# Expert projections as fp16 part products, counting products later in step 11, position bias transfers in the next block

**Profile.** How to read it: one execution, slowest core, us unless ns; L and a number is a source line. 1 busy time by engine, 2 the same in 40 slices (tenths; PEclk the granted TensorE clock), 3 DMA queues, 4 the chain that set the end, 5 groups by cost and what they waited for, 6 DMA issues and landing times. The chain is left out here.

```text
span 4179.6 us, 180937 instructions
## 1 busy us (share of the span) xinstructions
PE 3793.9 (91%) x76068; PEld 2618.1 (63%) x76068; DVE 2983.3 (71%) x14310; ACT 1775.9 (42%) x6271; POOL 329.1 (8%) x621
## 2 busy tenths in 40 slices
PE   4999557999999999999999999999999999999885
PEld 3777444666666666666666666666666666666553
DVE  2677655777777777777777777777777777777645
ACT  1111323444444444444444444444444444444434
POOL 1211000000000000000000000000000000000034
PEclk9889878999999999999999999999999999999998
DMA  2011479000000000000000000000000000000223
GB/s 68 21 40 43 162 125 62 3 6 6 6 6 6 6 6 6 6 6 6 6 6 6 6 6 6 6 6 6 6 6 6 6 6 6 6 6 5 62 56 97
DMA packets 153886, 94.68 MB, mean 23 GB/s; under 512 B 51749, under 2 KB 144677, under 8 KB 153093
## 3 DMA queue, kind: packets, MB, share of 16 engines
q1 hardware_dynamic: 148548, 73.97, 9.0%
q0 software_dynamic: 4544, 9.35, 0.7%
HBM read 49.82 MB, written 33.46 MB: 20 GB/s over the span
## 5 line engine op out<-in xcount | busy, mean ns | idle before, releaser
L1149 PE MATMUL psum<-room,h_parts 128*32 128x384 f16 x65536 | 2854.6, 329 | 76.5 <-DVE h_parts L1278 38.9
L1149 PEld LDWEIGHTS psum<-room,h_parts 128*32 128x32 f16 x65536 | 1870.9, 97 | 966.3 <-DVE h_parts L1278 269.9
L1240 DVE STREAM_TRANSPOSE turned<-psum 128x128 f32<-128x128 f32 x1024 | 311.6, 304 | 670.1 <-PE psum L1149 669.9
L1342 ACT ACTIVATE r_by<-gates 128x32 f32<-128x32 f32 x1024 | 255.0, 249 | 1020.1 <-DVE gates L1219 1020.1
L1266 DVE TENSOR_TENSOR_SCAN state<-w_by,h_terms 128x128 f32<-128x128 f32 x1024 | 435.2, 425 | 141.5 <-ACT h_terms L1348 2.3
L1351 ACT ACTIVATE h_parts<-state 128x32 f16<-128x32 f32 x1024 | 282.8, 276 | 503.3 <-DVE state L1266 503.3
L841 DVE CUSTOM_DVE_ANT_0 products<-routes 128x128 f32<-128x128 f32 x1855 | 479.9, 271 | 3.7 <-PEq L1090 1.9
L1258 DVE TENSOR_TENSOR_SCAN pre_n<-r_by,n_terms 128x96 f32<-128x96 f32 x1024 | 366.6, 358 | 24.2 <-ACT r_by L1342 4.1
L1219 DVE TENSOR_TENSOR gates<-turned 128x32 f32<-128x32 f32 x2048 | 365.7, 179 | 0.0
L1250 DVE STREAM_TRANSPOSE n_terms<-psum 128x128 f32<-128x128 f32 x1024 | 333.5, 326 | 0.0
L1348 ACT ACTIVATE h_terms<-pre_n 128x32 f32<-128x32 f32 x1024 | 270.0, 264 | 122.0 <-DVE pre_n L1258 5.2
(11 more groups left out here) (225 smaller groups left out, 2789.7 us busy)
## 6 DMA issues: line engine op xcount, KB each, us to landing
xs_room<-in_L_ffn_gru_w_hh_dram SPq DMA_DIRECT2D x16, 1536.0 KB, 6.9
pairs_scratch<-zero_row SPq DMA_DIRECT2D x1, 17280.0 KB, 111.9
room<-pairs_scratch SPq DMA_DIRECT2D x78, 64.5 KB, 1.8
bias_win<-xn_scratch SPq DMA_DIRECT2D x64, 64.0 KB, 2.4
room<-outs_scratch SPq DMA_DIRECT2D x32, 128.0 KB, 2.4
room<-in_L_attn_x_dram SPq DMA_DIRECT2D x8, 256.0 KB, 5.3
x_scratch<-room SPq DMA_DIRECT2D x8, 256.0 KB
xn_scratch<-room SPq DMA_DIRECT2D x8, 256.0 KB, 2.3
```

What stands on the lines that cost most here:

```text
L1149: last = nc.tensor.matmul(psum[32 * j:32 * j + 32, bank_of(k, half), 0:3 * P], h_parts[:, q, c, :], w_hh_s[:, s, half, 4 * c + j, :, :].re ...
L1240: nc.vector.transpose(turned[:, half, 0, :], gate_bank(k, half, 0)).then_inc(r_turned[half], 1)
```

**Starting point.**

| | us |
|---|---|
| three runs before | 4159.2, 4165.3, 4179.0 (median 4165.3) |
| the profiled execution | 4181.4, of which the span from first to last instruction is 4179.6 |
| busy in the span | PE 3793.9 (91%), PEld 2618.1 (63%), DVE 2983.3 (71%), ACT 1775.9 (42%), POOL 329.1 (8%) |
| blocks 1 and 2 | 0 to 44.0, 44.0 to 478.0 |
| blocks 3 and 4 | 478.0 to 530.6, 530.6 to 559.8 |
| block 5, the recurrence | 559.8 to 3890.2 |
| block 6 | 3890.2 to 4179.6 |

**Task.**

```python
# x: (8, 512, 128). First a neighbourhood attention with a position bias rpb, added back to x.
attn = einsum('bhld,bhlkd->bhlk', q, kg) + rpb[:, bidx]        # 13 neighbours, 16 heads
x = x + layernorm(attention(layernorm(x)))
# Then a mixture of 8 experts whose routing comes from a GRU over the 512 tokens.
h0 = hs.mean(axis=1) @ ctx_w.T + ctx_b                          # hs = layernorm(x)
for t in range(512): h = gru(h, hs[:, t])                       # h: (8, 1024)
routing = l2norm(h.reshape(B, S, 8, 128))
expr = (hs @ expr_w.T).reshape(B, S, 8, 128)                    # expert projections
scores = (1 - cosine(expr, routing)) * (1 + penalty)            # top 2 of 8 experts are taken
out = mixture_of_chosen_mlps(hs, scores) + shared_mlp(hs)
x = x + layernorm(out)
```

**Patch.** Three things. The expert projections become sums of fp16 part products: `exprT` is scaled by a power of two and split into two fp16 parts, which lie where `ctxT` was; `x_tile` holds the two fp16 parts of the tokens, taken from `x_parts`; and a call of `expr_products(e)` multiplies one token part with both weight parts of a pair of experts, two products of 256 columns. The scales are undone in ACT's copies. The scale needs a maximum over the partitions in block 3, and the split one ACT and one DVE instruction in block 4. The counting products move from ahead of step 11's state products to behind them. The sixteen transfers of the position bias move from the end of block 1 to the start of block 2, ahead of the GRU weights.

```diff
@@ block 1, sync @@
-                for t in range(TPS):
-                    lo, hi = (NS if t == 0 else 0), (P - NS if t == TPS - 1 else P)
-                    sp.dma_start(bias_win[lo:hi, t, :, :],
-                                 bass.AP(tensor=rpb.tensor, offset=NS, ap=[[0, hi - lo], [2 * K - 1, HEADS], [1, K]])
-                                 ).then_inc(bias_in, 16)
-                for n in range(NS):
-                    for row, t, col in ((n, 0, 2 * NS - n), (P - NS + n, TPS - 1, NS - 1 - n)):
-                        sp.dma_start(bias_win[row:row + 1, t, :, :], rpb[:, col:col + K].unsqueeze(0)).then_inc(bias_in, 16)
                 sp.wait_ge(in_ready, 16 * (3 + B))
@@ block 2, sync @@
+                for t in range(TPS):
+                    lo, hi = (NS if t == 0 else 0), (P - NS if t == TPS - 1 else P)
+                    sp.dma_start(bias_win[lo:hi, t, :, :],
...
                 for g in range(3):
                     sp.dma_start(raw[1][:, g * G:(g + 1) * G].rearrange("p (m k) -> p m k", k=C),
@@ block 3 @@
+            @block.gpsimd
+            def _(pool):
+                pool.wait_ge(e_topped, 1)
+                nc.gpsimd.partition_all_reduce(e_all[:, :], e_top[:, :], P, RMAX).then_inc(e_reduced, 1)
             @block.vector
             def _(dve):
+                nc.vector.tensor_reduce(e_top[:, :], exprT[:, :], axis=AX_X, op=ALU.max, apply_absolute_value=True).then_inc(e_topped, 1)
...
+                dve.wait_ge(e_reduced, 1)
+                nc.vector.tensor_scalar(e_all[:, :], e_all[:, :], 2.0 ** -100, None, ALU.max)
+                dve.drain()
+                nc.vector.tensor_scalar(e_exp[:, :], e_all[:, :].bitcast(U32), 0x7F800000, None, ALU.bitwise_and)
+                dve.drain()
+                nc.vector.tensor_scalar(e_scale[:, :], e_exp[:, :], -1.0, float(268 << 23), ALU.mult, ALU.add)
+                nc.vector.tensor_scalar(e_unscale[:, :], e_exp[:, :], float(14 << 23), None, ALU.subtract)
@@ definitions @@
-        x_tile = sb("x_tile", [P, P])
+        x_tile = sb("x_tile", [P, 2, P], F16)
+        expr_parts = ctxT[:, :].bitcast(F16).rearrange("p (s d) -> p s d", s=2)
         def expr_products(e):
-            return nc.tensor.matmul(psum[:, 6 + e // 4, (e % 4) * P:(e % 4 + 1) * P], x_tile[:, :],
-                                    exprT[:, e * P:(e + 1) * P], start=True, stop=True)
+            pair, s = e // 2, e % 2
+            for w in range(2):
+                last = nc.tensor.matmul(psum[:, 6 + pair // 2, pair % 2 * 2 * P:(pair % 2 + 1) * 2 * P], x_tile[:, s, :],
+                                        expr_parts[:, w, pair * 2 * P:(pair + 1) * 2 * P],
+                                        start=(s == 0 and w == 0), stop=(s == 1 and w == 1))
+            return last
...
-                last = nc.scalar.copy(routes[:, 1, 4 * h:4 * h + 4, :].rearrange("p e d -> p (e d)"), psum[:, 6 + h, :])
+                last = nc.scalar.activation(routes[:, 1, 4 * h:4 * h + 4, :].rearrange("p e d -> p (e d)"), psum[:, 6 + h, :],
+                                            ACT.Copy, scale=expr_unscale[:, 0:1])
@@ block 4 @@
-                nc.gpsimd.memset(x_tile[:, :], 0.0)
+                nc.gpsimd.memset(x_tile[:, :, :], 0.0)
+                nc.gpsimd.tensor_copy(ident_16[:, 1, :], ident[:, :])
+                nc.gpsimd.tensor_scalar(ident_16[:, 0, :], ident[:, :], -1.0, None, ALU.mult)
...
                 nc.gpsimd.memset(w_by[:, :, :, 1], 1.0).then_inc(cleared, 1)
-                nc.gpsimd.tensor_copy(ident_16[:, 1, :], ident[:, :])
-                nc.gpsimd.tensor_scalar(ident_16[:, 0, :], ident[:, :], -1.0, None, ALU.mult)
...
             @block.scalar
             def _(act):
+                act.wait_ge(h0_ps, 1)
+                nc.scalar.activation(expr_parts[:, 0, :], exprT[:, :], ACT.Copy, scale=e_scale_f[:, 0:1]).then_inc(expr_high, 1)
...
+                nc.vector.tensor_tensor(expr_unscale[:, :], e_unscale[:, :].bitcast(F32), h_unscale_f, ALU.mult)
...
+                dve.wait_ge(expr_high, 1)
+                nc.vector.scalar_tensor_tensor(expr_parts[:, 1, :], exprT[:, :], e_scale_f[:, 0:1], expr_parts[:, 0, :],
+                                               ALU.mult, ALU.subtract)
...
-                for e in range(NEXP):
-                    expr_products(e)
+                for pair in range(NEXP // 2):
+                    nc.tensor.matmul(psum[:, 6 + pair // 2, pair % 2 * 2 * P:(pair % 2 + 1) * 2 * P], x_tile[:, 0, :],
+                                     ident_16[:, :, :].rearrange("p s k -> p (s k)"), start=True, stop=True)
@@ block 5, POOL, k == 2 @@
-                        nc.gpsimd.tensor_copy(x_tile[:, :], xn2T[:, bass.ds(n * P, P)]).then_inc(tile_staged, 1)
+                        here = x_parts[:, bass.ds(n * SP_T, SP_T), :]
+                        nc.gpsimd.tensor_copy(x_tile[:, 0, :].rearrange("p (t b) -> p t b", b=B), here[:, :, B:2 * B])
+                        nc.gpsimd.tensor_scalar(x_tile[:, 1, :].rearrange("p (t b) -> p t b", b=B), here[:, :, 0:B],
+                                                -1.0, None, ALU.mult).then_inc(tile_staged, 1)
@@ block 5, PE @@
                         token_share(k + 1, 1)
-                        if k == 11 and n >= 2:
-                            pe.wait_ge(wrap_read, n + 2)
-                            count_pairs(pe, n - 2)
...
                     state_share(k, 0, range(HALF, CH)).then_inc(gates_ps[0], 1)
                     state_share(k, 1, range(EARLY, CH)).then_inc(gates_ps[1], 1)
+                    if k == 11 and n >= 2:
+                        pe.wait_ge(wrap_read, n + 2)
+                        count_pairs(pe, n - 2)
```

More of the change, by code:

```diff
@@ L122, in sandwich @@
         unscale = sb("unscale", [P, 1])
+        e_top = sb("e_top", [P, 1])
+        e_all = sb("e_all", [P, 1])
+        e_exp = sb("e_exp", [P, 1], U32)
+        e_scale = sb("e_scale", [P, 1], U32)
+        e_unscale = sb("e_unscale", [P, 1], U32)
+        e_scale_f = e_scale[:, :].bitcast(F32)
+        expr_unscale = sb("expr_unscale", [P, 1])
         in_ready = sem("in_ready")
@@ L346, in _ @@
             def _(sp):
+                for t in range(TPS):
+                    lo, hi = (NS if t == 0 else 0), (P - NS if t == TPS - 1 else P)
+                    sp.dma_start(bias_win[lo:hi, t, :, :],
+                                 bass.AP(tensor=rpb.tensor, offset=NS, ap=[[0, hi - lo], [2 * K - 1, HEADS], [1, K]])
+                                 ).then_inc(bias_in, 16)
+                for n in range(NS):
+                    for row, t, col in ((n, 0, 2 * NS - n), (P - NS + n, TPS - 1, NS - 1 - n)):
+                        sp.dma_start(bias_win[row:row + 1, t, :, :], rpb[:, col:col + K].unsqueeze(0)).then_inc(bias_in, 16)
                 for g in range(3):
@@ L630, in sandwich @@
         rec_lo = sem("rec_lo")
+        e_topped = sem("e_topped")
+        e_reduced = sem("e_reduced")
+        expr_high = sem("expr_high")
         def ih_place(g, h):
```

**Forecast.** The ordinary step was taken as bound by the chain over DVE and ACT, not PE. Terms -75.6 - 17.6 + 0 + 2.1 - 26.0 = -117.1 us, from 4165.3, gave 4048 us; range 4024 to 4080.

**Effect.** Faster: a run takes 2.8% less time than it did.

The changed kernel takes 4057.4 us (median of 4 runs, 4037.2 to 4067.3) against 4172.2 for the kernel before on the same chip (4 runs, 4159.2 to 4180.4): a ratio of 0.972, 95% interval 0.967 to 0.977. The gain of the medians is 114.8 us, where the sum gave 117.1. The forecast was 4048 (4048.2 unrounded), and 4057.4 is 9.2 above that: 6.9 of it because the kernel before came out at 4172.2 with its fourth run instead of 4165.3, 2.3 because the gain was that much smaller. The interval of the ratio is 96 to 136 us of gain, so that the two agree within 2.3 us is in part luck.

What follows compares the result with a forecast made beforehand.

Steps and rivals of the forecast that it cites:

- Bound: Recurrence: half 0's products, DVE and ACT, new state set the ordinary step of 6.15 us; the expert projection sits in PE's slack.
- Counting products: Step 11: removing the wait gains 75.6 us over 30 tiles; 12 long tiles regain the clock, 17.6 us.
- The 8 tiles near 102.1: Recurrence: left as they are, 0.4 us each; 3.5 us more gain if that went too.
- Expert projections: Recurrence's even steps: two fp16 products replace one fp32; taken as 0, bounds +15 and -26 us.
- The rule that spoke against the change: Recurrence, step 2: POOL's SBUF reads would block two-input DVE instructions by 0.3 to 0.6 us, up to 19 us in sum.
- rival (d): Recurrence: POOL's longer reads block DVE, or PE's products exceed the slack; +15 to +19 us, 4063 to 4067; chance 0.08.
- Bias: Start: block 2 begins at 18.0 us, gaining 26.0; bias add at 53.4, released by PE, margin 1.5 to 3.5.
- rival (c): Block 2: line 422 waits for the late bias, at worst all 26 us; 4053 to 4074; chance 0.09.
- Block 4: Preparation: DVE's split and one small instruction add 1.4 us; earlier `ident_16` delays `cleared` by under 1 us, costing 0.
- Block 3: Preparation: four small DVE instructions with two drains at the block's end add 0.7 us.
- a slow stretch in block 2: Block 2: PE at half clock for 37 us loses about 16 us; moving the block can give one more or less.
- the 99.6: Recurrence: line 844 should come at intervals of 99.2 to 99.6 us in all tiles from 1 on.

Runs made afterwards that it cites:

- e10: Changed kernel with six extra unread fp16 products of 256 columns ahead of the pair in four of a tile's eight even steps; 4120.6 us (one run).
- e4: Kernel before, with 22 x 4 unread products filling PE's stall ahead of the counting products' wait, order kept; 4161.4 us, ratio 0.995.
- e1: Kernel before, with only the counting products moved behind step 11's state products; 4071.0 us, ratio 0.975.
- e3: Kernel before, with only the fp16 expert projections and their preparation, neither of the two moves; 4176.7 us, ratio 1.000.
- e5: Changed kernel with the sixteen bias transfers of block 2 behind the four weight loads instead of ahead of them; 4090.1 us (one run).
- e6: Changed kernel with POOL's clearing and other preparation for the recurrence moved from block 4 to block 3; 4058.8 us.
- e2: Kernel before, with only the position bias transfers moved to the start of block 2; 4139.5 us, ratio 0.990.
- e9: Changed kernel with two extra unread fp16 products of 256 columns ahead of the pair in four of a tile's eight even steps; 4050.9 us (one run).
- e7: Changed kernel with the 17 MB zeroing of `pairs_scratch` moved from block 5 to block 2 in eight pieces, its tags left in place; 4030.1 us.

**Why the prediction was right, and where not.**

**Bound.** The reading that the ordinary step is set by the chain over DVE and ACT, and that the projection sits in slack, was right. The changed kernel shows the slack growing from 0.16 to 0.34 us with the step unchanged, and e10 shows where it ends.

**Counting products.** Predicted -75.6 for the stall and -17.6 for the clock, -93.2 together. In the 29 intervals 89.3 us went, and 2.3 in tile 31, behind the last marker; tiles 0 and 1 gave 3.2 of it back. e4 splits the two terms as the prediction did. The 8 tiles near 102.1 that I meant to leave as they are lost their 0.4 too in all but two cases (about 2.4 us more gain), and that came with the fp16 form and not with the count, as e1 keeps eight such tiles. Against it stands the 0.06 to 0.1 us a tile of the fp16 form (2 to 3 us). The two nearly cancel.

**Expert projections.** Predicted 0 with bounds of -26 and +15; e3 gives 1.000, and the tiles give at most +0.1 us x 30 = +3. The term was right and its bounds were wider than needed. The price of the pair was estimated at 0.55 us end to end and less when overlapped: it is 0.39, with a mean of 280 ns for one product. POOL's two instructions take 367 and 595 ns, in sum 0.96 us, a little over the 0.6 to 0.9 predicted. ACT's scaled copies have a mean of 684 ns. Where the 0.06 to 0.1 us come from was not found: the ordinary step is 6.16 where it was 6.15, which over 16 steps would be it, but that is at the trace's resolution.

**The rule that spoke against the change**, rival (d), is not seen in the recurrence. While POOL reads for `x_tile` from 1488.66 to 1489.61, DVE's additions with two SBUF inputs run at their usual 0.17 us:

```profile
1488.66 0.37 POOL L1170 COPY x_tile<-xs_room 128x128 f16<-128x128 f16 x1 [12.92 <-PE psum L851]
1489.01 0.60 POOL L1171 TENSOR_SCALAR x_tile<-xs_room 128x128 f16<-128x128 f16 x1
```

```profile
1488.69 0.17 DVE L1258 TENSOR_TENSOR gates<-turned 128x32 f32<-128x32 f32 x1
...
1489.02 0.17 DVE L1258 TENSOR_TENSOR gates<-turned 128x32 f32<-128x32 f32 x1
```

The same holds for the whole recurrence: of the DVE instructions of line 1258 in the changed kernel 93 overlap with one of POOL's two, and they take 0.17 to 0.19 us, the mean of all being 0.18. By the Trainium skill (page "SBUF — State Buffer", section "Who interferes with whom") one of the two would have been held in full; this trace does not agree, for this pair of instructions.

**Bias.** Start of block 2, start of the add and its releaser were right. The margin was put at 1.5 to 3.5 us, from issue times of block 1 and a landing of 2 to 4 us. It is 5.0: the sixteen issues took 28.9 us and not 29.8, and the last transfer lands 1.5 us after its issue (e5). The doubt in rival (c), that the issue times come from another place, was the right doubt: behind the weight loads the four large ones take half as long again.

**Block 4.** The size was right (+1.5 for +1.4), one step of its reasoning was not. I wrote that the earlier `ident_16` delays `cleared` by less than 1 us, ahead of h0's products, and costs 0. In truth POOL sets this stretch: DVE waits for its all-reduce before (2.62 us in the earlier trace rows) and after (5.40). DVE, POOL and PE in block 4 of the changed kernel:

```profile
499.54 0.17 DVE L916 TENSOR_SCALAR x_mean<-x_mean 128x8 f32<-128x8 f32 x1
...
506.27 0.25 POOL L900 MEMSET w_by<- 128x64 f32 x1
...
506.63 0.27 DVE L921 TENSOR_TENSOR h_terms<-psum,ctx_bias 128x64 f32<-128x64 f32 x1 [6.93 <-POOL w_by L900]
...
512.23 0.38 POOL L902 PARTITION_ALL_REDUCE h_all<-w_top  x1 [5.71 <-issue]
512.64 0.15 DVE L929 TENSOR_SCALAR h_all<-h_all 128x1 f32<-128x1 f32 x1 [5.40 <-POOL h_all L902]
```

and of the kernel before, with line 885 in the place of 916:

```profile
538.25 5.96 DVE L885 TENSOR_SCALAR x_mean<-x_mean 128x8 f32<-128x8 f32 x1
```

`cleared` did arrive late on DVE (of the 6.93 us of waiting the last 3.2, behind the end of PE's products for h0), but the all-reduce starts 5.7 us after POOL's last ordinary instruction whatever DVE does (5.97 before): 20.2 us into the block now, 20.0 before. The other 1.3 us are DVE's split, line 949 at 1.28, as predicted. POOL's queue shows what stands in these 5.7 us without a name in the timeline:

```profile
L902 POOLq MODIFY_POOL_CONFIG  x2: 7/7/7, 506.6 to 506.7; - x2
```

In the ten kernels that clear in block 4 the all-reduce starts 5.4 to 5.9 us behind these two instructions of its own line, and the iota at the block's start 6.6 to 7.3 us behind a like pair. In e6 the pair runs at 509.1, and the time is over before the input is there. e6 shows what the stretch costs when POOL has done its clearing earlier:

```profile
520.46 0.38 POOL L902 PARTITION_ALL_REDUCE h_all<-w_top  x1 [11.57 <-DVE w_top L924]
```

**Block 3** was +2.1 for +0.7. The four small instructions are there (491.01 to 491.67). The rest is not resolved: over all kernels run here block 3 takes 52.6 to 58.5 us, so 1.4 us of difference says nothing.

**The profiled execution against the median.** I wrote that a slow stretch in block 2 costs about 16 us and that one more or less comes with the place. That was right in kind: the long stretches at 1.2 GHz, 37 us each, number none in e1 (block 2 takes 406.3 us), one in the changed kernel and in e2, e3 and e9 (418 to 420), two in the kernel before, e4, e6 and e10 (433 to 434), three in e5 (453.7, of which 3.8 are its late bias). One costs 12 to 16 us. The one of the changed kernel, windows of PE as above:

```profile
208.00:245.00 37.00, 37.00 (x141) 0.51 0.03 7
```

This is the -14.4 of block 2 in the table, and more than the 10.9 us between the profiled gain (125.7) and that of the medians (114.8). It is not a part of the change: e3, which leaves block 2 as it was, has one stretch as well, and one profiled execution of each kernel cannot say how often each count occurs. For the other runs only the mean granted clock is on record, and it goes the same way: the shortest run of the changed kernel (4037.2 us) had 0.975, the longest (4067.3) 0.967. What decides their number stays open.

**Tile 0** is 2.4 us longer (155.3 for 152.8), tile 1 0.8 longer (99.94 for 99.15), and I predicted nothing for either; tile 1 is also over the 99.6 that I had named as the most. With the large transfer running beside them, intervals of tile 0 were 148.3 to 156.0 in the kernels that keep it in place, so the first is within what it varies by. The second comes with the fp16 form: tile 1 takes 99.94 in e3 too and 99.14 to 99.19 in e1, e2 and e4, and in e3 and the changed kernel it has two of the steps in which PE waits for ACT's high part.

**What to carry to other kernels.**

A product that waits for another engine, queued in the middle of a chain, costs its wait once for itself and once more where the idle time lowers the clock: move it behind the chain's own products, and use a kernel that fills the wait with useless work to tell the two costs apart. A wait for another engine ahead of a step's first load tells that the step has slack, but not how much (0.34 us of wait, 0.28 of slack here): fill it with useless work to find its size. A change inside that slack is worth nothing either way until the slack is used up. When one part of a profile is starved without a named releaser, look at what large transfer runs beside it: moving one 17 MB transfer took 41 us off one tile here, and 27 off the median (4057.4 to 4030.1, with intervals that overlap).

**What the runs showed of the hardware.**

- PE's granted clock fell to 1.2 GHz for part of a stretch of a few us behind 2.7 us of idle time, in 12 of 29 tiles, in 13 and 14 of them in e2 and e3, and never in e4, whose longest idle time in the same place is 0.4 us. In the kernel before each of these 12 low stretches begins at the end of the idle time or up to 0.6 us ahead of it. Which of the tiles are hit is not explained.
- In block 2 PE is at 1.2 GHz for 37 us while it is busy all the time, with 141 matmuls in it, 80 of them line 553's with 16 columns.
- A DVE instruction over 128x8 took 5.96 us while POOL ran its memsets, and 0.17 in the changed kernel and in e6. Its end (544.21) lies at the end of POOL's memsets and first copy (544.17). In the changed kernel it began 0.18 us ahead of POOL's next instruction and was spared. The other kernels agree: 5.6 to 6.0 us in e1, e2 and e4 and 2.1 to 2.3 in e3, e7 and e10, whose POOL instructions began first, by 0.09 to 0.43 us, and 0.17 in e5 and e9, where DVE's did. In e3, e7 and e10, with the copies of `ident_16` early in POOL's list, it ends 0.07 us behind the start of the first of them.
- POOL's all-reduce started 5.7 to 6.0 us behind ordinary instructions on POOL, and 5.4 to 5.9 behind the MODIFY_POOL_CONFIG of its line, though its input was there after 0.7 (the w_top reduction ends at 507.24, the last memset at 506.52); with none shortly before it, it started 0.13 us behind its input, in e6.
- While one transfer of 17 MB ran for 113 us, PE sat idle for 34 us in pieces of up to 4.5, waiting for nothing that the profile names; with it elsewhere, tile 0 took 41 us less, and 9 us of such idle time were left in it.
